# Local layers reordered over shared PSUM banks, with split-form projections, token shifts by DMA, and the last norm inside the steps

## The edit

- The projections to q, k, v and the two up-projections use operands split into a high and a low part of type float32r, and three matmuls of that type (high-high, high-low, low-high), where before one float32 matmul stood, which the trace lists as two instructions. The weights are split once for each layer, the activations in every step.
- The token shifts are three DMAs each, from SBUF to SBUF, instead of transposes and offset copies.
- q is no longer multiplied by its inverse norm; the norm is the scale of the exponential, and the row maximum is multiplied by it.
- Banks 4 to 7 are two pairs for scores, used in turn; banks 0 to 3 serve all other products. Every product first waits for the user that had its bank before.
- The order of parts in a step is new on all engines, with one more stage: attention of a sequence spans two steps, and the feed-forward part runs three steps after the projections.
- The last norm is done in the steps, sequence by sequence, four steps after the projections; the sequence is stored then. The bias b2 of the last layer is added to resid in the global part, and resid lies in device memory and is loaded by sequence in the second layer.
- The feed-forward norm's reciprocal deviation is computed on VectorE instead of GpSimd, and the copies of attention's outputs are on ScalarE instead of VectorE. All weights and tables but those of wqkv and w1 are loaded for both layers at the start of the local part.

```diff
+        def add_bias(b, k):
+            if isinstance(b, int) and b == 0:
+                wait_apart(pool, b2_loaded, 16, passed_pool)
+            else:
+                wait_apart(pool, base_stored, 16 * b, passed_pool)
+            wait_apart(pool, tiles_normed, b + 1, passed_pool)
+            nc.gpsimd.tensor_tensor(x_base[:, :].rearrange("p (t d) -> p t d", d=P),
+                                    x_sum[:, k & 1, :].rearrange("p (t d) -> p t d", d=P),
+                                    b2_last[:, :].unsqueeze(1).to_broadcast([P, TILES, P]), ALU.add).then_inc(base_ready, 8)
...
-    QK, V, SCORES, TURN, FEED = 0, 2, 3, 5, 7
-    GATED = V
...
+    X_AT, OUT_AT, H3_AT, DOWN_AT = 0, 1, 1, 2
+    QK_AT = ((3, 1, 2, 1), (1, 3, 3, 0))
+    TQ_AT, TK_AT, V_AT = (1, 0, 2, 3), (2, 3, 0, 2), (3, 0, 3, 1)
+    S_AT, PT_AT, W_AT = (4, 6, 4, 6), ((0, 0, 2, 3), (0, 3, 1, 1)), (0, 3, 2, 1)
+    GATE_AT, VALUE_AT = (0, 1, 0), (3, 2, 3)
...
+    def shift_tokens(sp, to, source, done):
+
+        half = P // 2
+        sp.dma_start(to[:, :, 0:half], source[:, :, 0:half]).then_inc(done, 16)
+        sp.dma_start(to[1:P, :, half:P], source[0:P - 1, :, half:P]).then_inc(done, 16)
+        sp.dma_start(to[0:1, 1:TILES, half:P], source[P - 1:P, 0:TILES - 1, half:P]).then_inc(done, 16)
...
+        @if_there
+        def shift_mid(n):
+            wait_apart(sp, mid_done, n + 1, passed_sp)
+            if not is_first(n):
+                wait_apart(sp, h2_done, n, passed_sp)
+            shift_tokens(sp, h2_in, x_mid, shifted)
+
+        @if_there
+        def load_resid(n, l):
+            if l == 0:
+                return
+            wait_apart(sp, mid_b_done, n, passed_sp)
+            sp.dma_start(resid_slot[:, :, :].rearrange("p t d -> p (t d)"),
+                         resid[bass.ds(n - NB, 1)].rearrange("b p c -> p (b c)")).then_inc(resid_loaded, 16)
+
+        @if_there
+        def store_out(n, l):
+            if l == 0:
+                return
+            wait_apart(sp, out_done, n - NB + 3, passed_sp)
+            sp.dma_start(rows[bass.ds(n - NB, 1)].rearrange("b p t d -> p (b t) d"), seq_tiles(work, n)).then_inc(stored, 16)
...
+        def multiply_parts(to, stationary, moving):
+            for j, (a, b) in enumerate(PARTS):
+                last = nc.tensor.matmul(to, stationary(a), moving(b), start=(j == 0), stop=(j == len(PARTS) - 1))
+            return last
...
+        def project_qk(n, t, i, users):
+            wait_freed(pe, users)
...
+        def scores(n, j, users):
+            wait_freed(pe, users)
...
-                nc.tensor.matmul(bank[:, SCORES + h, :], ident_b[:, :], mask_b[:, :], start=True, stop=True)
+                nc.tensor.matmul(bank[:, S_AT[j] + h, :], ident_b[:, :], mask_b[:, :], start=True, stop=True)
...
+        def step(s, l):
+            weigh_v(at(s, 2), 3, ((at(s, 2), ptB_taken, 4, 4),))
+            project_v(at(s, 1), 0, ((at(s, 2), ptA_taken, 4, 4), (at(s, 1), rope_done[1], 4, 3),))
...
+            turn_k(at(s, 1), 2, ((at(s, 0), hT_low, 1, 1), (at(s, 1), v_taken, 4, 2),))
+            project_qk(at(s, 0), 0, 1, ((at(s, 3), h3_taken, 1, 1), (at(s, 1), v_taken, 4, 4),))
+            turn_k(at(s, 1), 3, ((at(s, 1), ck_taken, 4, 1),))
+            project_qk(at(s, 0), 0, 0, ((at(s, 1), ck_taken, 4, 2),))
+            up_gate(at(s, 3), 0, ((at(s, 1), ck_taken, 4, 3), (at(s, 2), z_taken, 4, 1), (at(s, 4), gelu_done, 3, 3),))
+            scores(at(s, 1), 0, ((at(s, 2), exp_done, 4, 3),))
+            up_gate(at(s, 3), 1, ((at(s, 0), rope_done[1], 4, 1), (at(s, 3), h3_taken, 1, 1),))
+            up_value(at(s, 3), 0, ((at(s, 0), rope_done[0], 4, 1), (at(s, 1), ck_taken, 4, 2), (at(s, 2), ptA_taken, 4, 4), (at(s, 4), gated_done, 3, 3),))
...
+            project_qk(at(s, 0), 1, 1, ((at(s, 3), gated_done, 3, 1), (at(s, 0), rope_done[0], 4, 1),))
+            project_qk(at(s, 0), 2, 0, ((at(s, 1), ck_taken, 4, 4),))
+            scores(at(s, 1), 1, ((at(s, 2), exp_done, 4, 4),))
+            project_out(at(s, 2), layer_at(s, 2, l), 0, ((at(s, 0), rope_done[0], 4, 2), (at(s, 3), gelu_done, 3, 2),))
+            project_out(at(s, 2), layer_at(s, 2, l), 1, ())
...
+            up_value(at(s, 3), 1, ((at(s, 0), rope_done[0], 4, 3), (at(s, 1), ck_taken, 4, 4), (at(s, 2), z_taken, 4, 3), (at(s, 4), x_written, 1, NB + 1),))
+            scores(at(s, 1), 2, ((at(s, 1), exp_done, 4, 1),))
+            project_qk(at(s, 0), 3, 0, ((at(s, 2), mid_done, 1, 1), (at(s, 0), rope_done[0], 4, 2),))
+            up_value(at(s, 3), 2, ((at(s, 0), rope_done[1], 4, 3), (at(s, 3), gated_done, 3, 1),))
+            turn_half(at(s, 1), 0, 1, ((at(s, 0), rope_done[1], 4, 4), (at(s, 3), gelu_done, 3, 3),))
+            scores(at(s, 1), 3, ((at(s, 1), exp_done, 4, 2),))
...
+        def exponent(n, j):
+            act.wait_ge(max_ready, 4 * n + j + 1)
+            if j >= 2 or not is_first(n):
+                act.wait_ge(ptA_ready, 4 * n + j - 1)
+                act.wait_ge(ptB_ready, 4 * n + j - 1)
...
+                    u = TILES * h + m
+                    last = nc.scalar.activation(probs[:, j % 2, u, :], bank[:, S_AT[j] + h, m * P:(m + 1) * P], ACT.Exp,
+                                                bias=negmax[:, j % 2, h, m:m + 1], scale=q_norm[:, m, 2 * j + h:2 * j + h + 1],
+                                                accum_out=sums[:, j % 2, u:u + 1])
...
+        def take_high(n):
+            act.wait_ge(h3_taken, n + 1)
+            if not is_first(n):
+                act.wait_ge(g_ready, 3 * n)
+                act.wait_ge(a_ready, 3 * n)
+            nc.scalar.activation(h2T_parts[:, 0, :], h2T[:, :], ACT.Copy).then_inc(h3_high, 1)
+
...
+        def norm_out(n, l):
+            if l == 0:
+                return
+            act.wait_ge(chain_mid, CHAIN_MID * (n + 2))
+            tiles = seq_tiles(work, n)
+            for t in range(TILES):
+                last = nc.scalar.activation(tiles[:, t, :], tiles[:, t, :], ACT.Identity, bias=shift[:, t:t + 1],
+                                            scale=rstd[:, TILES + t:TILES + t + 1])
+            last.then_inc(out_done, 1)
...
+        def row_max(n, j):
+            dve.wait_ge(s_ready, 4 * n + j + 1)
+            nc.vector.tensor_reduce(rawmax[:, j % 2, :, :], bank[:, S_AT[j]:S_AT[j] + 2, :].rearrange("p h (m c) -> p h m c", c=P),
+                                    AX_X, ALU.max, negate=True).then_inc(raw_ready, 1)
+
+        @if_there
+        def scale_max(n, j):
+            if j == 0:
+                wait_apart(dve, q_norm_ready, n + 1, passed_dve)
+            wait_apart(dve, raw_ready, 4 * n + j + 1, passed_dve)
+            nc.vector.tensor_tensor(negmax[:, j % 2, :, :], rawmax[:, j % 2, :, :],
+                                    q_norm[:, :, 2 * j:2 * j + 2].rearrange("p m h -> p h m"), ALU.mult).then_inc(max_ready, 1)
+
...
+        def deviations(n, l):
+
+            mid = not (isinstance(n, int) and n == LSTEPS)
+            old = l > 0 and not (isinstance(n, int) and n == NB)
+            link = linker(dve, chain_mid, n, CHAIN_MID, passed_dve)
+            lo, hi = 0 if mid else TILES, 2 * TILES if old else TILES
+            if mid:
+                wait_apart(dve, moments_ready, n + 1, passed_dve)
+                if not is_first(n):
+                    wait_apart(dve, h2_done, n, passed_dve)
+            if old:
+                wait_apart(dve, out_moments, n - NB, passed_dve)
+                wait_apart(dve, out_done, n - NB + 1, passed_dve)
+            link(nc.vector.tensor_scalar(var[:, lo:hi], mv[:, lo:hi, 1], LN_EPS, None, ALU.add))
+            fast_rsqrt(nc.vector, link, rstd[:, lo:hi], var[:, lo:hi], tmp[:, lo:hi])
+            if old:
+                link(nc.vector.scalar_tensor_tensor(shift[:, :], mv[:, TILES:2 * TILES, 0], -1.0, rstd[:, TILES:2 * TILES],
+                                                    ALU.mult, ALU.mult))
+            else:
+                dve.sem_inc(chain_mid, 1)
...
+    resid = nc.dram_tensor("resid", (NB, P, SEQ), F32).ap()
...
-        resid = ctx.enter_context(nc.sbuf_tensor("resid", [P, NB * TILES, P], F32))
```

More of the change, by code:

```diff
@@ L636, in rsqrt, with fast_rsqrt @@
         link(engine.tensor_tensor(out, tmp, out, ALU.mult))
+def fast_rsqrt(engine, link, out, x, tmp):
+    link(engine.tensor_scalar(out.bitcast(I32), x.bitcast(I32), -0.5, RSQRT_SEED, ALU.mult, ALU.add))
+    for _ in range(NEWTON):
+        link(engine.tensor_tensor(tmp, out, out, ALU.mult))
+        link(engine.scalar_tensor_tensor(tmp, x, -0.5, tmp, ALU.mult, ALU.mult))
+        link(engine.scalar_tensor_tensor(out, tmp, 1.5, out, ALU.add, ALU.mult))
 NEWTON = 3
+FAST_LINKS = 1 + 3 * NEWTON
 RSQRT_LINKS = 1 + 4 * NEWTON
[L641 to L684, removed]
 def if_there(part):
@@ L697, in beyond_first, with at, layer_at, is_first @@
     return not (isinstance(n, int) and n == 0)
+def at(s, k, end=LSTEPS):
+    if isinstance(s, int):
+        return s - k if 0 <= s - k < end else None
```

(206 more changed lines are left out.)

905 lines of the change are left out of this document (416 added, 489 removed).

## The computation

```python
x = _layernorm(x + _L0_attn_ref(x, w_q, w_k, w_v, w_o))        # 16 heads, all 512 tokens
x = _layernorm(x + _L0_ffn_ref(x, ...))                         # two layers as below

def _layer(x, wqkv, qs, ksc, wo, lg, lb, w1, b1, w2, b2):
    h = shift_token(x)                       # half of the features come from the token before
    q, k, v = jnp.split(h @ wqkv, 3, axis=-1)
    q = l2norm(q) * qs
    k = l2norm(k) * ksc
    q, k = rotary_xpos(q, k)
    o = local_attention(q, k, v)             # own window and the one before, softmax
    x = x + o @ wo
    h = shift_token(x)
    h = (h - mu) / jnp.sqrt(var + 1e-05) * lg + lb
    a, g = jnp.split(h @ w1 + b1, 2, axis=-1)
    return x + (a * jax.nn.gelu(g, approximate=False)) @ w2 + b2
```

## Baseline

| | before |
|---|---|
| median of 3 runs | 3657.07 us (3656.38 to 3663.97) |
| the profiled execution | 3657.46 us, span 3655.7 us |
| busy: TensorE (PE), its weight loads (PEld) | 3269.0 us (89%), 2066.6 us (57%) |
| busy: VectorE (DVE), ScalarE (ACT), GpSimd (POOL) | 2455.0, 2214.0, 1836.4 us (67%, 61%, 50%) |
| mean granted TensorE clock | 0.978 of full speed |
| DMA | 68.17 MB, mean 19 GB/s |

### Profiler output for the unedited kernel

The page is one execution under the profiler, slowest core; times in us unless marked ns, Lnnn a source line. Parts: engine busy times, 40 slices in busy tenths (PEclk is TensorE's granted clock), DMA queues, the critical chain, the costliest instruction groups (busy, mean ns, idle before and its releaser), DMA issues. The chain is left out here.

```text
span 3655.7 us, 75681 instructions
## 1 busy us (share of the span) xinstructions
PE 3269.0 (89%) x25408; PEld 2066.6 (57%) x25408; DVE 2455.0 (67%) x4476; ACT 2214.0 (61%) x6000; POOL 1836.4 (50%) x2632
## 2 busy tenths in 40 slices
PE   7999999999999999999967888888878888888881
PEld 4666666666566666666634555555545555555551
DVE  5777777777777777777745667666666666666655
ACT  5666666666666666666634556555555556555551
POOL 2344443444344443444436666666656666666640
PEclk9999999999999999999978999999999999999996
DMA  3000000000000000000011101111011101111001
GB/s 82 1 10 10 10 2 10 11 10 10 2 10 11 10 10 2 10 7 7 7 40 27 26 13 26 26 26 26 13 36 35 25 14 26 26 26 25 14 21 46
DMA packets 53961, 68.17 MB, mean 19 GB/s; under 512 B 12594, under 2 KB 40796, under 8 KB 51676
## 3 DMA queue, kind: packets, MB, share of 16 engines
q1 hardware_dynamic: 53724, 65.23, 7.2%
HBM read 14.88 MB, written 4.19 MB: 5 GB/s over the span
## 5 line engine op out<-in xcount | busy, mean ns | idle before, releaser
L531 POOL TENSOR_SCALAR probs<-probs,rec 128x512 f32<-128x512 f32 x1024 | 695.4, 693 | 990.4 <-DVE rec L364 976.4
L484 ACT ACTIVATE probs<-bank,negmax 128x512 f32<-128x512 f32 x1024 | 692.5, 683 | 318.2 <-DVE negmax L359 294.9
L359 DVE TENSOR_REDUCE negmax<-bank 128x2 f32<-128x1024 f32 x512 | 622.7, 1216 | 372.7 <-PE bank L240 372.7
L249 PE MATMUL bank<-ident,probs 128*128 128x128 f32 x4096 | 573.9, 278 | 10.6 <-issue 8.1
L249 PEld LDWEIGHTS bank<-ident,probs 128*128 128x128 f32 x4096 | 452.7, 141 | 224.7 <-issue 160.8
L267 PE MATMUL bank<-probsT,v 128*64 128x512 f32 x2048 | 495.5, 605 | 0.9 <-DVE x_sum L388 0.9
L240 PE MATMUL bank<-kT,qT 64*128 64x512 f32 x3072 | 465.1, 420 | 1.6 <-DVE kT L354 1.4
L478 ACT ACTIVATE probsT<-bank 128x512 f32<-128x512 f32 x512 | 305.6, 597 | 225.4 <-PE bank L249 225.2
L1417 POOL TENSOR_TENSOR probs<-probs,rec 128x1024 f32<-128x1024 f32 x128 | 242.7, 1896 | 326.2 <-DVE rec L1274 326.2
L240 PEld LDWEIGHTS bank<-kT,qT 64*128 64x128 f32 x3072 | 267.5, 186 | 228.2 <-issue 116.8
L368 DVE COPY probsT<-bank 128x512 f32<-128x512 f32 x512 | 351.0, 686 | 38.5 <-PE bank L249 24.0
(11 more groups left out here) (117 smaller groups left out, 5540.5 us busy)
## 6 DMA issues: line engine op xcount, KB each, us to landing
v_mix<-v SPq DMA_DIRECT2D x32, 512.0 KB, 4.5
v_mix<-v SPq DMA_DIRECT2D x32, 384.0 KB, 6.3
x_slot<-work SPq DMA_DIRECT2D x32, 256.0 KB, 5.3
x_slot<-in_L_attn_x SPq DMA_DIRECT2D x16, 256.0 KB, 2.8
work<-in_L_attn_x SPq DMA_DIRECT2D x8, 512.0 KB, 7.3
resid<-x_sum SPq DMA_DIRECT2D x16, 256.0 KB, 2.3
work<-x_sum SPq DMA_DIRECT2D x16, 256.0 KB, 2.4
out<-resid SPq DMA_DIRECT2D x2, 2048.0 KB, 8.7
```

Source lines behind the costliest of these rows:

```text
L249: last = nc.tensor.transpose(bank[:, 4 + h, k * P:(k + 1) * P], probs[:, t, h, k * P:(k + 1) * P], ident[:, :])
L359: nc.vector.tensor_reduce(negmax[:, t, :], bank[:, 2 * (t % 2):2 * (t % 2) + 2, :], AX_X, ALU.max, negate=True).then_inc(max_ready, 1)
L484: last = nc.scalar.activation(probs[:, t, h, :], bank[:, 2 * (t % 2) + h, :], ACT.Exp, bias=negmax[:, t, h:h + 1], accum_out=sums[:, t, h: ...
L531: nc.gpsimd.tensor_scalar(probs[:, t, h, :], probs[:, t, h, :], rec[:, t, h:h + 1], 1.0, ALU.mult, ALU.mult).then_inc(normed, 1)
```

## Forecast, written ahead of the run

The prediction took TensorE's work plus its stalls to bound the kernel: 3657 - 184 (shorter steps) - 50 (last norm moved into steps) + 35 (deeper pipeline, splits) = 3458 us. It predicted 3455 us, range 3340 to 3580.

## Timing with the edit

Run time went down by 3.8%.

The changed kernel takes 3521.4 us (median of 4 runs, 3517.41 to 3525.65) against 3658.0 us; the ratio is 0.9624, 95% interval 0.9607 to 0.9641. It is 137 us faster.

The account below looks back on a forecast made before the run.

Parts of the forecast that it names:

- the 184 us forecast: Steps of the local part: 45 us instead of 50.75, 5.75 us saved in each of 32 steps.
- 35 were allowed: Start and drain: one or two partly filled pipeline steps, plus splits of weights and the bias, cost 35 us.
- What bounds the kernel: In the steps: TensorE sets the pace, busy about 44 us of 50.75; the other 6 to 7 us are stalls.
- The split products, 1 to 2 us a step forecast: Projections: 18 products in split form, 0.94 us against 1.0 us each, save TensorE 1 to 2 us a step.
- TensorE needs 42 us a step, by the forecast: TensorE's work in a step falls from about 44 to about 42 us through split products and removed transposes.
- VectorE, an estimated 38 us: VectorE's work in a step: gains two splits, scaled maxima and a reciprocal chain, loses four copies; 38 us.
- The transposes removed, 1.2 us a step: Token shifts: DMAs remove 8 transposes, 0.60 us for each four, saving TensorE 1.2 us a step.
- Most stalls go, 3 us stay, 45 us a step: TensorE's waits: second score banks and extra stage remove most of 6 to 7 us; a step takes 45 us.
- The strongest way to end slower: In-order engines wait for each other over four shared banks: step 52 us, kernel 3682 us; chance of slower 0.12.
- The end, 50 us saved, and 35 us back: Last norm's 60 us tail shrinks to about 10 us inside the steps; deeper pipeline and splits cost 35 us.

## Looking back

### Why the prediction was right in direction, and where its terms were off

The prediction said 3455 us, with 3340 to 3580 as its range; the kernel takes 3521.4 us. The direction and the range held, the range in part by luck: from the first to the last sequence the steps gave 109 of the 184 us forecast, and 11 us of these came from the change of layer, which the sum did not have; the start and the drain cost 18.7 us where 35 were allowed. The gain of 137 us has three measured parts. The last norm, moved into the steps, shortened the end: from the last addition to work to the end of the program the trace shows 10.6 us instead of 60.4. The split form of the products: with float32 products put back, the rest unchanged, the kernel took 3569.2 us, 48 us more. The change of layer, 48.97 instead of 62.78 us against steps of 47.82 and 50.76, gave another 11 us, as TensorE no longer waits 12.5 us there for a DMA of tables. The rest, about 28 us net of a start that is 10 us and a drain that is 8 us longer, belongs to the new order with its second pair of score banks, its extra stage and the DMA shifts; the runs don't divide it further.

- **What bounds the kernel.** The prediction took TensorE's work for what sets the pace, plus its stalls. That holds only in part. In a step of the changed kernel in-order engines wait for each other, and added work of TensorE counted only as far as no wait behind it took it up: 2.7 us more work in a step, with float32 products, lengthened it by 1.3 us, and 0.9 us more, with eight transposes added where x is turned, by nothing (3522.3 us).
- **The split products, 1 to 2 us a step forecast.** The prediction said that they give little. As TensorE's work this term was mis-sized. The prediction took one lone product of 0.94 us, with its tail, for the price; three in a row take 2.33 us, 0.78 us each, against 1.0 us in float32. The float32 run shows 2.7 us of work saved in a step. On the time it was worth 48 us, 1.3 us in a step: inside the forecast, but only because the other half vanished in waits.
- **TensorE needs 42 us a step, by the forecast.** It needs 38.9 us: that is its busy time in a kernel that computes the same, with the copies to v_mix and the copy of the q norms placed elsewhere in their queues, where the granted clock was 1.00. VectorE, an estimated 38 us, works 39.3 us of a step, and 36.5 us in that kernel.
- **The transposes removed, 1.2 us a step.** No run shows that the kernel gained by their removal: with eight more transposes, put where x is turned and not where the removed ones stood, TensorE worked 0.9 us longer in a step and the kernel took 3522.3 us, 1 us more.
- **Most stalls go, 3 us stay, 45 us a step.** This is the step that failed. A step takes 47.8 us. The old stalls are gone, but TensorE idles 7.3 us of it, more than the 6.2 us before, and works 1.6 us longer than in the last kernel named here, 40.5 against 38.9 us, as the granted clock is 0.94 and not 1.00. The main cause is a new wait that the order of parts brought and the prediction passed over. The values v are copied by DMA to v_mix, in which a window and the one before it share a tile, and these copies stand in SyncE's queue behind the second token shift. That shift waits for x_mid, the sequence with its attention output added, until 20 us after v is complete, and then holds the queue another 8 us, 6.5 us of them at its third DMA. TensorE then waits 4.3 us for v_mix. With the v_mix copies issued ahead of the shift that wait was gone and the kernel took 3444.9 us. A second wait of the same kind stood behind it: VectorE copies the q norms, which wait for GpSimd, ahead of a feed-forward norm that needs nothing of them. With that copy moved back as well, the kernel took 3366.1 us and a step 42.5 us. So the order of entries in SyncE's DMA queue and of instructions on VectorE cost 155 us, more than the 66 us by which the kernel is slower than forecast.
- **The strongest way to end slower** was the in-order engines waiting for each other over the four shared banks. In-order waits did take a part of the gain back, but not over the banks: at 42.5 us a step the same four banks serve the same products. The DMA queue and VectorE's order, not the banks, were what the forecast should have walked through.
- **The end, 50 us saved, and 35 us back.** The end gave 49.8 us, so this term was right. What came back at the start and in the drain was 18.7 us; the 35 were an estimate that no row gave.

On the lower clock: TensorE stood still 4.3 us, and the granted clock was then 0.50, 1.2 of 2.4 GHz, while 64 small products took 3.5 instead of about 2.1 us. The Trainium skill, "TensorE: Matmul & The Clock Gate", Part 1: The HAM clock gate, says that a gate passes half of the clock's pulses or all of them, by how busy the array has lately been; the traces agree, with 0.50 behind the wait and 1.00 over ten steps of the kernel in which the v_mix copies and the copy of the q norms were moved.

### What to carry to other kernels

When a change moves copies to a DMA queue, read that queue as an engine: list its entries in order with what each waits for, and put no entry that is ready early and needed early behind one that is ready late. Do the same for each in-order engine of a software pipeline, for parts of different sequences share one line. Price work taken from the busiest engine by the wait that stands next behind it; if there is one, the work is worth that much less.

### What the runs showed of the hardware that was not expected

- In the second shift, two DMAs of 128 and 127 KB between places in SBUF, cut in pieces of 256 bytes, took 0.7 us each to issue; whatever came third took 6.3 to 6.5 us, a DMA of 0.8 KB or one of 512 KB alike. In its usual place, behind the third DMA, the 512 KB copy took 0.54 us to issue. While the queue was held, the DMA engines moved 17 GB/s at a share of 0.08 of 16, little more than one engine's work, against 53 GB/s in the 2.6 us before. The queue seems to hold until pieces in front have drained; which limit it meets, and why those pieces run on so few engines, the runs don't show, as none gave the 127 KB DMA another shape. The Trainium skill, "DMA: Bandwidth & Descriptors", Issuing engines are not separate DMA queues, says that issuing from several engines saves only the sequencer's time, usually small beside the DMA itself; here one issue held its queue 6.5 us, beside 5.9 us from issue to landing of the second v_mix copy (384 KB), and the measurement decides. No run issued these copies from another engine.
- Four instructions of VectorE that scale and shift 128x128 within SBUF took 1.12 us in the changed kernel, and 3.91 us with the v_mix copies moved, where GpSimd multiplied in SBUF beside them for 4.05 us. The Trainium skill, "SBUF — State Buffer", Who interferes with whom, says that such instructions can take a port pair that GpSimd shares, and that the later one then waits; the trace agrees.
- Operations of VectorE on 4 columns, in the reciprocal chain, took 0.16 to 0.17 us, and 0.84 to 1.01 us while GpSimd scaled k, for 4.05 us from 2453.02 us on; VectorE's timeline of the changed kernel:

```profile
2452.44 0.16 DVE L1500 TENSOR_SCALAR var<-mv 128x4 f32<-128x4 f32 x1
...
2453.07 1.01 DVE L663 TENSOR_TENSOR tmp<-rstd 128x4 f32<-128x4 f32 x1
2454.24 0.84 DVE L664 SCALAR_TENSOR_TENSOR tmp<-var,tmp 128x4 f32<-128x4 f32 x1 [0.15 <-DVE tmp L663]
...
2457.55 0.16 DVE L665 SCALAR_TENSOR_TENSOR rstd<-tmp,rstd 128x4 f32<-128x4 f32 x1
```
